# The split of a head's maxima moved from VectorE to GpSimd, and row collection spread over eight heads

### What does this kernel compute?

```python
xn = _layernorm(x)
# attention: q, k, v from xn @ w_qkv.T, rope on q and k
scores = jnp.einsum('blhd,bmhd->bhlm', q, k) * scale
attn = jax.nn.softmax(scores, axis=-1)
out = jnp.einsum('bhlm,bmhd->blhd', attn, v).reshape(B, L, D)
s = jnp.einsum('bld,ed->ble', out, w_out)
# experts: each row goes to expert argmax(xn @ gate_w.T)
inter = jnp.square(jax.nn.relu(g)) * u
inter = inter * onehot.T[:, :, None]
g = _silu(jnp.einsum('etd,edh->th', inter, wd))
return x + s * g
```

### What was edited?

For the heads whose maxima are merged behind the experts (heads 7 to 31), VectorE keeps the merge and the transpose. The rounding to the high part, as an addition of zeros, and the subtraction for the low part are done by GpSimd, with a semaphore behind each; the transpose stands behind the first reduction of step 11, where the subtraction was, instead of behind the last one. The 32 collecting transfers are issued four a head, over eight heads, ahead of each head's split, instead of eleven, eleven and ten around two copies of v. The first seven heads are split as before.

```diff
--- before.py
+++ after.py
@@ -208,6 +208,7 @@
         pos = cut([NT]).bitcast(mybir.dt.int32)
         expert = cut([NE // FP]).bitcast(mybir.dt.int32)
         packed_f = cut([NE // FP])
+        nothing = cut([KB])
 
         ps = ctx.enter_context(nc.psum_tensor("ps", [P, 8, 512], F32))
 
@@ -272,6 +273,9 @@
         a_scored = [sem(f"a_scored{i}") for i in range(len(GROUPS))]
         a_reduced = [sem(f"a_reduced{i}") for i in range(len(GROUPS))]
         mrow_ready = sem("mrow_ready")
+        best_ready = sem("best_ready")
+        high_ready = sem("high_ready")
+        low_ready = sem("low_ready")
         shift_loaded = [sem(f"shift_loaded{i}") for i in range(2)]
         loaded = [sem(f"loaded{i}") for i in range(2)]
         scored = [sem(f"scored{i}") for i in range(8)]
@@ -914,8 +918,18 @@
                     if not last_pair or (s == 0 and ahead < KB):
                         reduce(g + AHEAD, (s + 1 + ahead // KB) % 2, ahead % KB, u)
                     k = 2 * (ahead - KB) + u // 2
-                    if u != 1 and 0 <= k < CUTS and coming:
-                        cut_maxima(k, pi * 2 + (s + 1), 1 - s, s, (pi + 1) * 64)
+                    if u != 1 and coming:
+                        if isinstance(pi, int) and pi < FB:
+                            if 0 <= k < CUTS:
+                                cut_maxima(k, pi * 2 + (s + 1), 1 - s, s, (pi + 1) * 64)
+                        elif k == 0:
+                            for v in range(len(GROUPS)):
+                                dve.wait_ge(a_reduced[v], past((pi * 2 + (s + 1)) * KB))
+                            nc.vector.tensor_reduce(best_m, most[1 - s], AX.X, ALU.max).then_inc(best_ready, 1)
+                        elif k == 2:
+                            dve.wait_ge(low_ready, pi * 2 + (s + 1 - 2 * FB))
+                            dve.wait_ge(shift_loaded[s], (pi + 1) * 64)
+                            nc.vector.transpose(mrow, mpart).then_inc(mrow_ready, 1)
 
             def pair(pi, last_pair):
 
@@ -947,12 +961,11 @@
                 pair(pi, False)
                 assert count[0] == 2 * (CUTS - 1)
             experts()
+            base[0], count[0] = FB * (2 * (CUTS - 1)) + (SETUP_STEPS + CUTS - 1), 0
             with dve.Fori(FB, NP - 1) as pi:
-                base[0], count[0] = pi * (2 * (CUTS - 1)) + (SETUP_STEPS + CUTS - 1), 0
                 pair(pi, False)
-                assert count[0] == 2 * (CUTS - 1)
-            base[0], count[0] = (NP - 1) * (2 * (CUTS - 1)) + (SETUP_STEPS + CUTS - 1), 0
             pair(NP - 1, True)
+            assert count[0] == 0
 
             base[0], count[0] = base[0] + count[0], 0
             dve.wait_ge(sums_spread, 1)
@@ -993,6 +1006,7 @@
             nc.gpsimd.iota(tile_no, [[1, NE]], base=0, channel_multiplier=0, allow_small_or_imprecise_dtypes=True)
             for z in range(FP):
                 nc.gpsimd.memset(places[:, z:z + 1], float(E ** z))
+            nc.gpsimd.memset(nothing, 0.0)
             for i in range(2):
                 nc.gpsimd.memset(held[i][:, 0:KB, :], 0.0)
             for s in range(2):
@@ -1123,6 +1137,15 @@
                 pool.wait_ge(chunk_loaded, 16 * 2 * (m + 1))
                 nc.gpsimd.tensor_tensor(onum[:, m, :], onum[:, m, :], orec, ALU.mult).then_inc(chunk_weighed, 1)
 
+
+            def cut_maxima(head):
+
+                n = head - 2 * FB
+                pool.wait_ge(best_ready, n)
+                pool.wait_ge(mrow_ready, head)
+                TT(mpart[:, 0:KB].bitcast(F32R), best_m, nothing, ALU.add).then_inc(high_ready, 1)
+                pool.wait_ge(high_ready, n)
+                TT(mpart[:, KB:2 * KB].bitcast(F32R), best_m, mpart[:, 0:KB], ALU.subtract).then_inc(low_ready, 1)
 
             for s in range(2):
                 stage(0, 0, s, 0)
@@ -1142,18 +1165,21 @@
             for s in range(2):
                 stage(0, FB, s, FB)
             stage_down()
-            collect(0, SC)
-            stage(0, FB + 1, 0, FB + 1)
-            collect(SC, 2 * SC)
-            stage(0, FB + 1, 1, FB + 1)
-            collect(2 * SC, NT)
-            for m in range(1, NC):
+            for j in range(FB, 2 * CP - 1):
+                for s in range(2):
+                    n = 2 * (j - FB) + s
+                    collect(NT * n // (2 * (2 * CP - 1 - FB)), NT * (n + 1) // (2 * (2 * CP - 1 - FB)))
+                    cut_maxima(2 * j + s + 1)
+                    stage(0, j + 1, s, j + 1)
+            weigh(0)
+            for m in range(2, NC):
                 b, first = divmod(m * CP, H // 2)
-                skip = max(0, FB + 2 - m * CP)
-                with pool.Fori(first + skip, first + CP) as j:
+                with pool.Fori(first, first + CP) as j:
                     for s in range(2):
+                        cut_maxima((j + b * (H // 2)) * 2 + (s - 1))
                         stage(b, j, s, j + b * (H // 2))
                 weigh(m - 1)
+            cut_maxima(2 * NP - 1)
             pool.wait_ge(chunk_loaded, 16 * 2 * (NC + 1))
             nc.gpsimd.tensor_tensor(onum[0:P - DH, NC - 1, :], onum[0:P - DH, NC - 1, :], orec[0:P - DH, :],
                                     ALU.mult).then_inc(chunk_weighed, 1)
```

### Where does the old version spend its time?

The page is one execution under the profiler, slowest core; times in us unless marked ns, Lnnn a source line. Parts: engine busy times, 40 slices in busy tenths (PEclk is TensorE's granted clock), DMA queues, the critical chain, the costliest instruction groups (busy, mean ns, idle before and its releaser), DMA issues.

```text
span 1456.2 us, 31933 instructions
## 1 busy us (share of the span) xinstructions
PE 1431.8 (98%) x11180; PEld 637.9 (44%) x11180; DVE 1337.8 (92%) x1960; ACT 1191.0 (82%) x2382; POOL 167.6 (12%) x237
## 2 busy tenths in 40 slices
PE   7999999999999999999999999999999999999988
PEld 5655444444474444444444444444444444444426
DVE  6689999999957999999999999999999999999806
ACT  3653488988878989889888988988898889889990
POOL 5333333200012221000010000000000000000110
PEclk9999999999999999999999999999999999999999
DMA  5875243427364455333333353223333532333323
GB/s 185 274 206 145 69 84 79 80 40 136 49 206 96 84 122 90 50 49 49 49 49 49 49 101 48 45 45 42 46 48 49 105 45 41 49 42 49 71 70 120
DMA packets 80347, 120.08 MB, mean 82 GB/s; under 512 B 28995, under 2 KB 66755, under 8 KB 73283
## 3 DMA queue, kind: packets, MB, share of 16 engines
q1 hardware_dynamic: 74258, 106.34, 36.9%
q0 software_dynamic: 3072, 8.39, 2.5%
q10 hardware_dynamic: 2896, 3.62, 0.7%
HBM read 77.67 MB, written 39.71 MB: 81 GB/s over the span
## 4 chain that ended last, share of the span: by engine, by line
PE 94%; ACT 2%; DVE 1%; DMA 1%; issue 1%; SPq 0%; POOL 0%; ACTq 0%; POOLq 0%
PE ps L1272 39%; PE ps L1286 37%; PE ps L1260 5%; PE ps L1188 3%; ACT arena L675 2%; PE ps L1487 2%; PE ps L1189 1%; PE ps L1221 1%; PE ps L1421 1%; PE ps L1213 1%; PE ps L1450 1%; PE ps L1376 1%; PE ps L1200 1%; PE ps L1165 0%; PE ps L1175 0%
## 5 line engine op out<-in xcount | busy, mean ns | idle before, releaser
L1260 PE MATMUL ps<-ks,qs 48*128 48x512 f32 x1984 | 687.6, 442 | 0.0
L1272 PE MATMUL ps<-qs,ks 50*128 50x512 f32 x2048 | 677.6, 434 | 1.2 <-ACT arena L656 0.5
L826 DVE TENSOR_REDUCE arena<-ps 128x1 f32<-128x512 f32 x992 | 632.0, 670 | 7.9 <-PE ps L1260 7.7
L675 ACT ACTIVATE arena<-ps 128x512 f32<-128x512 f32 x1056 | 566.5, 605 | 78.1 <-PE ps L1272 66.2
L829 DVE TENSOR_REDUCE arena<-ps 128x1 f32<-128x1024 f32 x496 | 597.8, 1205 | 1.3 <-PE ps L1260 1.3
L675 ACT ACTIVATE x_sb<-ps 128x512 f32<-128x512 f32 x992 | 535.2, 598 | 58.5 <-PE ps L1272 41.5
L1272 PEld LDWEIGHTS ps<-qs,ks 50*128 50x128 f32 x2048 | 326.7, 184 | 475.0 <-issue 172.2
L1260 PEld LDWEIGHTS ps<-ks,qs 48*128 48x128 f32 x1984 | 324.1, 184 | 10.9 <-issue 3.0
L1286 PE MATMUL ps<-arena 128*32 128x256 f32 (+1 forms) x3104 | 307.6, 468 | 5.7 <-ACT arena L675 4.1
L1286 PE MATMUL ps<-x_sb,arena 128*32 128x256 f32 (+1 forms) x2960 | 290.2, 464 | 0.0
L1286 PEld LDWEIGHTS ps<-arena 128*32 128x32 f32 x3104 | 62.3, 107 | 125.2 <-issue 125.2
(11 more groups left out here) (118 smaller groups left out, 613.9 us busy)
## 6 DMA issues: line engine op xcount, KB each, us to landing
qs<-parts_d SPq DMA_DIRECT2D x186, 128.0 KB, 4.4
ks<-parts_d SPq DMA_DIRECT2D x186, 128.0 KB, 5.1
parts_d<-arena SPq DMA_DIRECT2D x64, 256.0 KB, 2.8
xs_d<-arena SPq DMA_DIRECT2D x13, 384.0 KB, 3.6
arena<-xs_d SPq DMA_DIRECT2D x13, 384.0 KB, 3.4
ys_d<-arena SPq DMA_DIRECT2D x13, 384.0 KB, 2.8
x_sb<-in_x SPq DMA_DIRECT2D x2, 2048.0 KB, 13.1
onum_d<-arena SPq DMA_DIRECT2D x124, 32.0 KB
```

Source lines behind the costliest of these rows:

```text
L675: nc.scalar.activation(prob_of(pi, s, kb)[:, c * W:(c + 1) * W], ps[:, bank, :], ACT.Exp, scale=SCALE).then_inc(exp_done[bank], 1)
L826: nc.vector.tensor_reduce(most[head_slot][:, tile, u:u + 1], ps[:, AB + lo, :], AX.X, ALU.max).then_inc(a_reduced[u], 1)
L1260: ins = nc.tensor.matmul(ps[:, AB + c, :], qs[head_slot][ABASE:ABASE + KR, tile * P:(tile + 1) * P].bitcast(F32R), ks[head_slot][ABASE:ABA ...
L1272: nc.tensor.matmul(ps[:, bank, :], ks[s][at:at + KS, kb * P:(kb + 1) * P].bitcast(F32R), qs[s][at:at + KS, c * W:(c + 1) * W].bitcast(F32R ...
```

### How fast was the old version?

| | |
|---|---|
| median of three runs | 1458.0 us (1457.97 to 1459.25) |
| the profiled execution's own time | 1457.91 us |
| its span in the profile | 1456.2 us |
| TensorE (PE) busy | 1431.8 us, 98% |
| VectorE (DVE) busy | 1337.8 us, 92% |
| ScalarE (ACT) busy | 1191.0 us, 82% |
| GpSimd (POOL) busy | 167.6 us, 12% |
| mean granted TensorE clock | 0.997 of full |

### What did the forecast say?

The prediction took VectorE's stream without idle time to bound the kernel behind the experts. Taking out two instructions saves 25 x 0.16 = 4.0 us, with GpSimd's added work expected to fit: 1454.1 us, range 1452.6 to 1457.4 us.

### Faster or slower?

About level: a run takes 0.35% less time than it did.

| | before | after |
|---|---|---|
| median, 6 runs each | 1458.33 us | 1453.06 us |
| lowest and highest | 1457.63, 1459.25 us | 1452.38, 1454.34 us |
| profiled execution: own time, span | 1457.91, 1456.2 us | 1454.34, 1452.6 us |

The ratio is 0.9965, with a 95% interval from 0.9952 to 0.9978: faster by 0.35%, inside the forecast range and 0.5 us above its lower edge.

What follows compares the result with a forecast made beforehand.

Steps and rivals of the forecast that it cites:

- What bounds the kernel there: Behind the experts: VectorE's score reductions have no idle time, so whatever VectorE no longer does comes off the end.
- How many heads gain: Behind the experts: heads 7 to 31, 25 heads, each get back 0.16 us, 4.0 us in all.
- The price of an instruction: VectorE's cast and subtraction: each lasts 0.15 us, but the next instruction starts after 0.08 us; 0.16 us per head.
- What GpSimd adds: Between best maximum and transpose: two small operations with handshakes take 1 us on GpSimd and fit in about 2.5 us.
- The margin of the transfers: Spread-out transfers: fourth issued 21.7 us behind the copy, best maximum some 23 us behind; about 1 us left in worst group.
- The rival, a GpSimd held by transfers: In most of eight heads VectorE waits about 1.5 us: 12 us lost, 4 won, 1466 us; slower by over 0.2%: 0.11.
- 4.0 us forecast: Heads 7 to 31: the total saving from taking the cast and subtraction off VectorE, 25 x 0.16 us.

### Why was the prediction right, and where a step of it missed?

Forecast were 1454.1 us, from 4.0 us saved; measured were 1453.06 us against 1458.33 us before. The main cause: behind the experts VectorE's instruction stream has no gap and sets the length of every head. The change took two 16-column instructions per head out of it. From 37.70 us a head went to 37.53 us, and 24 heads from 904.72 to 900.80 us. With two plain instructions of the same shapes given back, on other data and with no waits, the 24 heads took 904.69 us and the kernel 1457.4 us, as before the change (904.72 us; 1458.0 us over the 29 executions beside it).

- **What bounds the kernel there: right.** VectorE's reductions had no idle time in 600 us, before and after. What it saves therefore comes off the end: 3.92 us over 24 heads in the profiles, 0.163 us a head.
- **How many heads gain: 24 and not 25.** The forecast counted every head whose split moved. The last split lies where VectorE's reductions have run out. There the transpose waited 0.63 us for GpSimd, and the interval to the next reciprocal stayed as it was, 28.69 and 28.68 us. The miss is worth 0.16 us.
- **The price of an instruction: right.** The prediction took the distance between starts, 0.08 us, and not the duration, 0.15 us. For 25 heads that gave 4.0 us; the durations, 0.30 us for the two, would have given 7.5 us. The Trainium skill, in "VectorE: DVE Perf Modes", section "The TRN2 errata — SBUF-src ops pay a fixed extra latency per instruction", counts for VectorE from SBUF to SBUF 58 cycles and, without a perf mode, one for each column, at 0.96 GHz; an estimate from that for 16 columns is 0.077 us. The trace agrees where starts are compared, 0.08 us; the recorded duration is 0.15 us.
- **Whether the waits for its own earlier step had a price: in the full stream they had none.** The two instructions with no waits cost as much as the two old ones that each waited for the one before. The old ones had at least one reduction of the scores between them and the step they waited for. At head 31, where nothing stood between, they started 0.21 to 0.23 us apart and not 0.08 us, so a wait for the instruction just ahead may well cost; how much of that is the wait was not tried. By the Trainium skill, "VectorE: DVE Perf Modes", section "The DRAIN you can't avoid", chained VectorE instructions took the same time with a semaphore behind each as with one behind the last, so the count of instructions is what to cut. The heads here agree for waits that are met in time, 904.72 us with the waits and 904.69 us without.
- **What GpSimd adds: right, and hidden.** Predicted was 1 us from the best maximum to both parts, where 2.5 us were there. Measured: 0.84 us from the start of the best maximum, and the transpose starts 1.6 us later still. Only behind the last reductions, at head 31, did it show.
- **The margin of the transfers: missed.** The forecast put the fourth transfer 21.7 us behind the copy of v and left 1 us. In the same head it came 14.5 us behind, and GpSimd waited at least 7.5 us for the best maximum in each of the eight heads. The 21.7 us were read from a block in which the first transfer behind the copy had to wait for one that was still under way, and the fourth fell on a slow one (7.2 us of idle time before it). In the changed kernel each group of four starts with nothing under way, and none waited more than 6.4 us for the one before. The error only made the rival look likelier than it was.
- **The rival, a GpSimd held by transfers: its mechanism is real, but it did not occur.** The forecast gave it 1.5 us of waiting in each of eight heads, 12 us lost. In the changed kernel no transfer held GpSimd past a best maximum. With the split on GpSimd and the transfers in blocks of eleven, eleven and ten, the transposes of three heads waited 36.3 us, those heads were 43.8 us too long, and the kernel took 1500.5 us (one execution). A wait is thus dearer than its length, by 2.3 to 2.6 us each for waits of 7 to 17 us; what short ones of 1.5 us cost was not tried. The spreading of the transfers gives nothing by itself (1458.2 us, 904.66 us for the 24 heads), but without it the move of the split loses 42 us instead of winning 5.
- **4.0 us forecast, 5.3 us by the medians.** The medians also hold different shares of executions at slightly different clocks. TensorE's mean granted clock is 0.999 in some executions of either kernel and lower in others, down to 0.993 before and to 0.997 after. At 0.999 the kernel before has a median of 1456.7 us (12 executions, taken later) and the changed one 1452.9 us (4): 3.8 us. The experiments fall into the same two groups at 0.999: 1456.6 us with the transfers spread alone (4 executions), 1456.6 us with the two instructions given back (6), 1452.5 us with the transpose at its old place (2). In the profiles that difference in clock lies around the end of the experts, which the change hardly touches. From 440 to 450 us the mean granted clock is 0.83 in the changed kernel and in the kernel before, between the levels of 1.2 and 2.4 GHz, and 1.00 in that with the transfers spread alone. The interval from the reciprocal of the head ahead of the experts to the next goes with it: 88.5 us in the first, 88.3 us in the second and 86.9 us in the third. So nothing of the change is needed to explain the 1.3 us beyond the sum, and its heads show none of it; that the mix of clocks makes up all of it is likely but not shown.

### What carries over to other kernels?

Where one engine's stream has no idle time, price each instruction in it by the distance from its start to the next start, and move even tiny ones to an idle engine; removing waits on the same engine gave nothing here where they were met before they were reached. Before a step is moved onto an idle engine, read what else stands in that engine's program order ahead of it: a chain of transfers that each wait for the one before held a 0.2 us operation for 19 us here (best maximum at 573.52 us, the split at 592.87 us, with the blocks of eleven), and cutting the chain into pieces that end ahead of the step cost nothing. For gains of some tenths of a per cent, measure one period of the steady stretch in the trace, which repeats within 0.01 us here before the change and 0.08 us after it, rather than whole executions, which scatter by 2 us (6 of the changed kernel) to 8 us (29 of the kernel before).

### What did the runs show of the hardware that was not expected?

- Recorded durations of VectorE can change while nothing else does. In the changed kernel's profile the narrow reductions last 734 ns and the wide ones 1270 ns (means from 600 to 1200 us), against 668 and 1204 ns before, and starts are still 0.60 and 1.13 us apart. With the transpose at its old place, and the same length of a head, they last 666 and 1202 ns. So VectorE's busy time sums would have told of a slower engine where there was none.
- An instruction of VectorE starts while the one before is still recorded: 0.08 us into one of 0.15 us, and 0.60 us into one of 0.67 us. The split of 16 columns costs VectorE 0.08 us for each of its two instructions; on GpSimd the two operations start 0.29 us apart with a wait between them.
- The collecting transfers, each behind the one before, are issued mostly some 3.0 us apart and up to 8.7 us apart at other times (568.19 to 576.84 us in the kernel with the blocks); where VectorE did not wait for GpSimd they did not lengthen the heads, 37.70 us with and without them in the kernel before.
